# Attention on angles: sines of eight batches per visit of the sine table, angles prepared eleven slots ahead

### What is the reference?

```python
def _L1_attn_ref(x, w_q, b_q, w_k, b_k, v_w, out_w):
    ...
    theta_q = x_heads / (1.0 + jnp.abs(w_q)) + b_q
    sin_q, cos_q = _lut_sin_cos(theta_q)
    Q = jnp.concatenate([cos_q, sin_q], axis=-1)
    theta_k = x_heads / (1.0 + jnp.abs(w_k)) + b_k
    sin_k, cos_k = _lut_sin_cos(theta_k)
    K = jnp.concatenate([cos_k, sin_k], axis=-1)
    V = (x @ v_w.T).reshape(B, S, N_HEADS, D_HEAD)
    scores = jnp.einsum('bqhe,bkhe->bhqk', Q, K) / SCALE
    ...
    attn = jax.nn.softmax(scores, axis=-1)
    out = jnp.einsum('bhqk,bkhd->bqhd', attn, V).reshape(B, S, D)
    return out @ out_w.T
...
x = _layernorm(x + _L1_attn_ref(x, ...), axis=-1)
```

### What does the change do?

One sine instruction covers eight batches, in the slots -4, 4, 12 and 20, where before it covered four, in the slots -4, 0, 4, ..., 24. The buffers of angles and sines hold 16 batches (8 before) and those of the inputs all 32 (16 before), so that loads wait for nothing. The loop starts at slot -11, and angles are prepared eleven slots ahead of their scores (seven before).

```diff
-        x_t = sb("x", [P, 16, P])
+        x_t = sb("x", [P, 32, P])
-        u, an, sn = sb("u", [P, 2, 4 * P]), sb("an", [P, 8, 4 * P], I32), sb("sn", [P, 8, 4, P])
+        u, an, sn = sb("u", [P, 2, 4 * P]), sb("an", [P, 16, 4 * P], I32), sb("sn", [P, 16, 4, P])
...
-        STEPS = range(-7, NB + 5)
+        STEPS = range(-11, NB + 5)
...
-                if n >= 16:
-                    sp.wait_ge(s_y, n - 15)
-                sp.dma_start(x_t[:, n % 16, :], x_in[n]).then_inc(xl[n % 16], 16)
+                sp.dma_start(x_t[:, n % 32, :], x_in[n]).then_inc(xl[n % 32], 16)
...
-                if live(t + 9):
-                    load(t + 9)
+                if live(t + 13):
+                    load(t + 13)
...
-                pool.wait_ge(s_sn, n // 4 + 1)
+                pool.wait_ge(s_sn, n // 8 + 1)
...
-                if live(t + 8):
-                    scaled(t + 8)
+                if live(t + 12):
+                    scaled(t + 12)
...
-                if live(t + 7):
-                    angles(t + 7)
+                if live(t + 11):
+                    angles(t + 11)
...
-                act.wait_ge(s_an, 4 * n + 4)
-                since(act, s_st, 4 * (n - 1))
-                since(act, s_qm, 4 * (n - 1))
-                at = 4 * (n % 2)
-                act.activation(sn[:, at:at + 4, :, :].rearrange("p n f q -> p (n f q)"),
-                               an[:, at:at + 4, :].rearrange("p n q -> p (n q)"), ACT.Sin, scale=STEP,
+                act.wait_ge(s_an, 8 * n + 8)
+                since(act, s_st, 8 * (n - 1))
+                since(act, s_qm, 8 * (n - 1))
+                at = 8 * (n % 2)
+                act.activation(sn[:, at:at + 8, :, :].rearrange("p n f q -> p (n f q)"),
+                               an[:, at:at + 8, :].rearrange("p n q -> p (n q)"), ACT.Sin, scale=STEP,
                                bias=mpi[:, :]).then_inc(s_sn, 1)
...
-                if t % 4 == 0 and live(t + 4):
-                    sines(t // 4 + 1)
+                if t % 8 == 4 and live(t + 4):
+                    sines((t + 4) // 8)
...
-                since(dve, s_sn, a // 4 - 1)
-                dve.tensor_scalar(an[:, a % 8, :], u[:, a % 2, :].bitcast(I32), LUT - 1, None,
+                since(dve, s_sn, a // 8 - 1)
+                dve.tensor_scalar(an[:, a % 16, :], u[:, a % 2, :].bitcast(I32), LUT - 1, None,
...
-                if live(t + 7):
-                    rounded(t + 7)
+                if live(t + 11):
+                    rounded(t + 11)
```

More of the change, by code:

```diff
@@ L786, in trig_attention @@
         first, consts, ready, blank = sem("ident_loaded"), sem("consts_loaded"), sem("consts_ready"), sem("blanks_ready")
-        xl, stored = sem("x_loaded", 16), sem("y_stored", 4)
+        xl, stored = sem("x_loaded", 32), sem("y_stored", 4)
         s_xs, s_at, s_u, s_an, s_sn = (sem(n) for n in ("x_scaled", "angles_transposed", "angles_rounded",
@@ L837, in scaled @@
             def scaled(a):
-                pool.wait_ge(xl[a % 16], 16 * (a // 16 + 1))
+                pool.wait_ge(xl[a % 32], 16 * (a // 32 + 1))
                 since(pool, s_at, a - 1)
-                heads = x_t[:, a % 16, :].rearrange("p (h d) -> p h d", d=DK).unsqueeze(2).broadcast_to([P, H, 2, DK])
+                heads = x_t[:, a % 32, :].rearrange("p (h d) -> p h d", d=DK).unsqueeze(2).broadcast_to([P, H, 2, DK])
                 for k in range(2):
@@ L844, in masked @@
             def masked(n):
-                pool.wait_ge(s_sn, n // 4 + 1)
+                pool.wait_ge(s_sn, n // 8 + 1)
                 since(pool, s_st, n - 3)
-                pool.tensor_tensor(qm[:, n % 4], sn[:, n % 8, 0:2, :].unsqueeze(2).broadcast_to([P, 2, 2, P]),
+                pool.tensor_tensor(qm[:, n % 4], sn[:, n % 16, 0:2, :].unsqueeze(2).broadcast_to([P, 2, 2, P]),
                                    pmask[:, :].unsqueeze(1).unsqueeze(3).broadcast_to([P, 2, 2, P]),
@@ L896, in scores @@
                         rows = slice(32 * r, 32 * r + 32)
-                        mm = pe.matmul(p_st[r][:, 2 * f * P:2 * (f + 1) * P], sn[rows, t % 8, 2 + f, :],
+                        mm = pe.matmul(p_st[r][:, 2 * f * P:2 * (f + 1) * P], sn[rows, t % 16, 2 + f, :],
                                        qm[rows, t % 4, f, :, :], start=False, stop=True, skip_group_check=True)
@@ L910, in turned @@
             def turned(w):
-                pe.wait_ge(xl[w % 16], 16 * (w // 16 + 1))
+                pe.wait_ge(xl[w % 32], 16 * (w // 32 + 1))
                 since(pe, s_v, w)
-                pe.transpose(p_pj[:, 0:P], x_t[:, w % 16, :], idn[:, :]).then_inc(s_tr, 1)
+                pe.transpose(p_pj[:, 0:P], x_t[:, w % 32, :], idn[:, :]).then_inc(s_tr, 1)
             def values(w):
@@ L934, in output @@
                 pe.matmul(p_y[:, 0:P], oT[:, o % 2, :], wo_s[:, :], start=True, stop=False)
-                pe.matmul(p_y[:, 0:P], idn[:, :], x_t[:, o % 16, :], start=False, stop=True).then_inc(s_y, 1)
+                pe.matmul(p_y[:, 0:P], idn[:, :], x_t[:, o % 32, :], start=False, stop=True).then_inc(s_y, 1)
             for t in STEPS:
```

### What did one profiled run look like?

How to read it: one execution, slowest core, us unless ns; L and a number is a source line. 1 busy time by engine, 2 the same in 40 slices (tenths; PEclk the granted TensorE clock), 3 DMA queues, 4 the chain that set the end, 5 groups by cost and what they waited for, 6 DMA issues and landing times. The chain is left out here.

```text
span 1358.8 us, 32432 instructions
## 1 busy us (share of the span) xinstructions
PE 1081.7 (80%) x12018; PEld 837.0 (62%) x12049; DVE 685.1 (50%) x1907; ACT 629.9 (46%) x1466; POOL 578.9 (43%) x1115
## 2 busy tenths in 40 slices
PE   6999579999459999999368887769987830899965
PEld 5888456666348888888245555446655520799952
DVE  2777447777464445444355554437788750121203
ACT  3666336767323333333046666426665610544413
POOL 1444415455430000000256665424457876556643
PEclk9999859999869999999679899959999965899988
DMA  1111111111118200100100000012311110432224
GB/s 47 34 33 34 35 30 37 41 38 32 51 68 259 66 23 25 34 25 16 51 1 21 25 25 15 17 51 95 101 38 55 42 32 19 67 62 50 50 88 125
DMA packets 87702, 66.57 MB, mean 49 GB/s; under 512 B 11434, under 2 KB 81477, under 8 KB 86052
## 3 DMA queue, kind: packets, MB, share of 16 engines
q1 hardware_dynamic: 80100, 56.67, 14.8%
q0 software_dynamic: 4864, 6.08, 1.6%
q10 hardware_dynamic: 2592, 1.85, 0.5%
HBM read 36.23 MB, written 29.84 MB: 49 GB/s over the span
## 5 line engine op out<-in xcount | busy, mean ns | idle before, releaser
L1765 POOL DMA_INDIRECT pairs<-L1f_yo,L1f_xg x88 | 87.9, 998 | 62.4 <-DVE L1f_yo L1890 37.4
L1510 POOL TENSOR_TENSOR L0f_vare<-L0f_mv,L0f_eps 128x4 f32<-128x4 f32 x8 | 2.2, 279 | 251.5 <-DVE L0f_mv L1654 251.5
L695 DVE TENSOR_REDUCE L0x_nmax<-bank 128x4 bf16<-128x512 f32 x128 | 81.6, 679 | 50.1 <-PE bank L409 50.1
L94 PE MATMUL bank<-L0f_a_high,L0f_h_high 128*128 128x512 f32 x256 | 102.6, 401 | 3.3 <-DVE L0f_a_low L87 3.2
L695 DVE TENSOR_REDUCE L1x_nmax<-bank 128x4 bf16<-128x512 f32 x128 | 81.9, 681 | 44.1 <-PE bank L409 44.1
L94 PE MATMUL bank<-L0f_a_high,L0f_h_low 128*128 128x512 f32 x256 | 101.0, 395 | 0.0
L94 PE MATMUL bank<-L0f_a_low,L0f_h_high 128*128 128x512 f32 x256 | 101.0, 395 | 0.0
L550 ACT ACTIVATE L1x_probs<-bank 128x512 f32<-128x512 f32 x128 | 73.0, 602 | 23.1 <-PE bank L393 23.1
L550 ACT ACTIVATE L0x_probs<-bank 128x512 f32<-128x512 f32 x128 | 73.0, 603 | 20.7 <-PE bank L393 20.7
L1813 PEld LDWEIGHTS bank<-L1r_w,L1f_hid 128*120 128x120 f32 x704 | 80.0, 183 | 1.0
L1813 PE MATMUL bank<-L1r_w,L1f_hid 128*120 128x128 f32 x704 | 80.6, 272 | 0.0
(11 more groups left out here) (325 smaller groups left out, 3047.1 us busy)
## 6 DMA issues: line engine op xcount, KB each, us to landing
slots<-L0f_void SPq DMA_DIRECT2D x4, 1340.6 KB, 17.0
L1f_xg<-slots SPq DMA_DIRECT2D x8, 670.3 KB, 9.1
pairs<-L0f_zero SPq DMA_DIRECT2D x4, 1024.0 KB, 18.5
L1r_w<-in_e SPq DMA_DIRECT2D x2, 2048.0 KB, 8.9
L1f_ab<-pairs SPq DMA_DIRECT2D x16, 256.0 KB, 4.0
L0a_x<-in_x SPq DMA_DIRECT2D x32, 64.0 KB, 2.2
between<-L0a_y SPq DMA_DIRECT2D x32, 64.0 KB, 1.5
L0x_x<-between SPq DMA_DIRECT2D x32, 64.0 KB, 1.8
```

The source lines that it names most:

```text
L94: mm = pe.matmul(out, w.bitcast(F32R), x.bitcast(F32R), start=start and k == 0, stop=stop and k == 2)
L695: dve.tensor_reduce(nmax[:, m % 2, 32 * g:32 * g + 4], bank_of("rows", m, g).rearrange("p (h k) -> p h k", k=P), AX_X, ALU.max, negate=Tru ...
L1765: pool.indirect_dma_start(parts[3], bass.IndirectOffsetOnAxis(ap=at, axis=0), yo[0:TS, e % 2, t, :], None, bounds_check=TOP_K * NB * P - 1 ...
```

### How long did it take before?

| what | value |
|---|---|
| median of 3 executions | 1362.4 us (1358.13 to 1363.32) |
| the profiled execution's own time, its span | 1360.7 us, 1358.8 us |
| busy over the span: TensorE, VectorE, ScalarE, GpSimd | 1081.7, 685.1, 629.9, 578.9 us |
| sines in this stage: count, mean of one | 8, 2002 ns |
| table loads before a sine, before an exponential | 8 and 8, 1283 ns each |
| angles prepared alone, 680 to 685 us: busy TensorE, VectorE, GpSimd, ScalarE | 2.17, 3.76, 3.05, 0.00 of 5.00 us |
| mid-stage, 745 to 765 us: busy TensorE, VectorE, GpSimd, ScalarE | 16.50, 11.33, 12.56, 12.96 of 20.00 us |
| granted TensorE clock, 680 to 685 and 745 to 765 us | 0.50, 0.91 of full speed |

### Did it help?

The edit hardly moved the run time (+0.34%).

The changed kernel takes 1365.53 us, the median of 15 runs (1361.5 to 1370.9). The kernel before, in as many, takes 1361.8 us (1357.9 to 1366.96). The medians differ by 3.7 us. The ratio, which is that of the means of these runs, is 1.0034, with a 95% interval from 1.0019 to 1.005: 4.6 us more on 1361.8, somewhere between 2.6 and 6.8. A small loss, within 0.5% by the middle of the interval.

The account below looks back on a forecast made before the run. No engine is full in the fourth stage; each slot is a chain through all engines, held up by whatever delays ScalarE's norm. 9.6 + 2.0 - 2.3 - 3.8 = +5.5 us on 1362.4 gives 1367.9 us, range 1362 to 1373.5.

Parts of the forecast that it names:

- The start: Start of the fourth stage: four more slots prepare angles before any score, at 2.40 us each, +9.6 us.
- The first sine: Start of the fourth stage: the first sine ends 2.0 us later after its start; first mask and scores wait, +2.0 us.
- The late slots without angles: End of the fourth stage: four more slots without angles to prepare last 4.65 us in place of 5.22, -2.3 us.
- The removed visits: Slots 0 to 24: seven visits at 2.46 us, 17.2 us, become three at 4.46, 13.4 us, saving 3.8 us.
- the added half of a sine: Slots 4, 12, 20: each sine at most twice 2.00 us, the added half with no idle time to fill.
- strongest way to the other side: Sine slots: TensorE idles about 2 us longer, returns at low clock; last slots regain nothing; loss 9 us, 1371.4 us; slower 0.38.
- the gain would be far below the table loads removed: Steady part: a visit costs less than its own work, partly filling ScalarE's idle time; saving 3.8 us, not the loads' full price.

### Why was the prediction right?

The main cause of the measured outcome is the longer start. Angles are prepared eleven slots ahead of their scores, where it was seven, and every engine works through its program in order, so four more slots of 2.40 us pass before any score. (A slot is one pass of the loop; in the first ones only angles are prepared.) From the first scaling to the first exponentials it is 33.88 us after 23.47, +10.4 us. Behind that the stage is 5.1 us shorter, and 5.3 us of loss remain in the two traces; the runs have 4.6 us (ratio 1.0034). With the angles eleven slots ahead but sines of four batches the kernel lost 0.53% and its start was 10.1 us longer, although its first sine ended 8.3 us before anything used it; with only the buffers changed it lost nothing (ratio 1.0001). Point by point:

- The start was forecast at four slots of 2.40 us: right. Against the kernel with the changed buffers alone, the longer distance cost 9.7 us.
- The first sine was forecast to hold up the scores by 2.0 us more. It did take 3.71 us in place of 2.00, but the first exponentials came only 10.4 us later, not 11.6: beside the four slots 0.8 us showed. The sine started 9.6 us later and ended 11.3 us later, but what stood between its end and the first exponentials shrank from 8.3 to 7.4 us: the angles of one more batch were rounded inside the long sine (done at 698.4 us, the sine at 698.9; before at 691.0 and 689.6). Against the kernel with the long start and sines of four batches, whose start takes 33.60 us, the long sine adds only 0.3 us. The term was mis-sized, by 1.2 us or more; the changed kernel and the two with added matmuls, all with the long sine, have starts of 33.9 to 35.4 us, so the size itself is uncertain by as much.
- The late slots without angles were forecast to save 2.3 us, 4.65 us in place of 5.22 in four slots more: right in the size. The three that lie clear of a visit measure 4.65 us; the fourth is the second slot of the last visit and is counted in its price below.
- A visit is one trip to the sine table, with a table load on either side of the sine. The removed visits were forecast to save 3.8 us, 13.4 after 17.2. They saved 2.8: over the two slots that a visit touches, the seven before cost 19.3 us beyond ordinary slots (2.4 to 2.95 for each of six, and 3.5 for the first, in slot 0, measured against the same two slots of the changed kernel) and the three after 16.5 (4.87, 5.45 and 6.19). Both prices were sized too low, that of the long ones more. The step that failed is that the added half of a sine would cost its own 2 us and no more: TensorE, idle for 3.88 us behind its scores, came back at the lower of its two clocks (granted 0.50, that is 1.2 GHz). With matmuls added that keep it busy during the sine, the granted clock stayed at 1.00 and the three visits cost 12.8 us in place of 16.5, below the 13.4 forecast; the kernel's ratio was 1.0021 in place of 1.0034, with intervals that overlap. The prediction had named this fall of the clock as its strongest way to the other side, with a loss of 9 us. It came, but the loss did not: the late slots gave back what was forecast, the start took less, and the clock's price was 3.7 us over the three visits. In the kernel before, TensorE came back from the sines of the slots 4 to 24 without it, its first matmuls at 0.46 us.
- That the gain would be far below the table loads removed was right, and is the point that decides the sign. ScalarE has 11.5 us less work in the stage after the change (eight table loads of 1.28 us, and 14.8 us of sines after 16.0), and 2.8 us of it arrive. Four empty visits added to the kernel before, each a sine of one column that nothing reads with its two table loads, 2.85 us of ScalarE's work, cost 0.73 us each in the trace (0.8 by the runs): the sine's table load falls into the 1.55 us in which ScalarE waits for the norm's shift, and half of the exponential's is caught up in the next slot. Four visits fewer at that price are 2.9 us. That this meets the 2.8 us is chance: of the four visits gone, the one in slot 0 took its sine along into the start, which saves more than two table loads, and the low clock took 3.7 us back.

So the time was met partly by luck: 1.2 us too much at the start and 1.0 us too much saved on the visits cancel. The sum was forecast at +5.5 and the traces have +5.3.

The Trainium skill, on the page "ScalarE: Activation LUTs", section "What ACT_TABLE_LOAD costs", gives 1283 ns for a table load, and the trace agrees: 1283 ns, mean of four. The same section adds about 1380 ns of drain to every switch, and this trace does not: the exponentials end at 726.41 us, the load starts at 726.43, and the sine 1.30 us after it. Its rule for an instruction whose bias is an operand of one number per partition, 280 + 0.833 N ns, gives an estimate of 3692 ns for 4096 columns; measured were 3709.

The same skill's page "TensorE: Matmul & The Clock Gate", section "HAM oscillation — how this bites in real kernels", describes matmul bursts that come back cold after every wait for a DMA. Here the wait is for ScalarE, and the traces agree in the main: the granted clock was 0.50 behind each wait of 3.88 us in the changed kernel, and 1.00 when the wait was filled. Once, in the kernel with matmuls added one slot too early, it was still 1.00 behind an unfilled wait of 3.89 us.

### What carries over to other kernels?

Batching more work per table visit has two prices to set against the loads it removes: the pipeline must be filled deeper before the first result (here 4 x 2.40 us, once), and the longer instruction holds up whatever waits behind it on the same engine. A table load is worth only what it adds to the slot, not its length: look at what the engine would do in its place, and where it would wait anyway, a load is free. With 32 batches and 0.7 us a visit, four visits fewer could not pay for four slots of filling. What was not run is a program that lets the first scores go ahead of the later batches' angles; with sines of four batches the order of the program, and not the first sine, set the start, so the price of filling may not be fixed.

### What did the runs show of the hardware that was not expected?

A sine that is longer by 1.7 us lengthened its slot by 2.3 us, 10.6 after 8.3, because another engine's clock fell while it waited: TensorE's first matmuls behind the wait took 0.77 us in place of 0.46, and matmuls whose result nobody reads, put into that wait, made the kernel's visits shorter by 1.2 us each on average. Twelve of them in place of fourteen, one slot earlier, made each of three slots 2.1 us longer.

The fall of the clock is not settled by the length of the wait alone. Of six unfilled waits of 3.88 or 3.89 us (three in the changed kernel, three with matmuls added too early), TensorE came back from five at 0.75 to 0.77 us and from one at 0.46. Of 24 waits of 2.18 us, behind sines of four batches in four traces, it came back from five at 0.76 or 0.77 and from 19 at 0.46 or 0.47. That alone made the same visit last 8.90 or 8.28 us, and moved a stage by up to 1.9 us from one trace to another.

One sine instruction over 4096 columns took 3.71 us, two over 2048 took 2.00 each: the fixed part of one is about 0.3 us (an estimate: 2 x 2.00 - 3.71).
